# Output projection of the mixture layers in plain fp32, scaling by halves of the batches, and newly drawn orders of parts

## What was changed

The output weights are no longer split into a high and a low part: the pieces of the split cover the other weights alone, 584 columns each where they had 712. Y_hi and Y_lo give way to one fp32 tensor Y, copied by ScalarE (m_y_kept), and m_out multiplies it with the weights as they were loaded, in one plain fp32 matmul where three fp32r ones stood. The scaling, the turn, the copy and the wait of m_out go by halves of two batches; before, the scaling went in one piece and the turn and the copy by halves of the 256 columns. VectorE's m_y_low is gone. The two lists of MIX_ORDER are other permutations, and a few numbers of SLOT and ROWS_B differ by up to 1.9.

```diff
-PIECE = MIX_WORDS // PIECES
+PIECE = KT * MIX_COLS // PIECES
...
 MIX_ORDER = {
     0: (
...
-        "variance 3", "invert 3", "gated 3", "scale 3", "x 2", "between 3", "turn 3", "y_low 3", "out 3",
-        "y_high 3", "x 3",
+        "scale 3", "invert 3", "out 2", "x 2", "between 3", "turn 3", "out 3", "y_kept 3", "x 3",
...
-        "square 3", "invert 3", "gated 3", "root 3", "y_high 3", "y_low 3", "scale 3", "x 3", "out 3",
+        "x 2", "total 3", "turn 3", "variance 3", "square 3", "gated 3", "invert 3", "root 3", "scale 3",
+        "y_kept 3", "out 3", "x 3",
...
 SLOT = {
-    "norm": -43.1, "turn": -38.9, "latent": (-32.7, -32.8, -29.2), "keys": -24.4, "ct": -24.2, "swap": -5.2,
-    "swap_sin": -5.7, "query": -8.2, "cos": -7.5, "q_sum": -4.95, "high": -3.1, "low": -3.0,
...
+    "norm": -42.6, "turn": -38.8, "latent": (-32.7, -32.8, -29.2), "keys": -24.0, "ct": -22.3, "swap": -5.2,
+    "swap_sin": -5.7, "query": -8.3, "cos": -7.5, "q_sum": -5.95, "high": -3.2, "low": -3.0,
...
+            m["Y"] = al("Y", [P, KT, SEQ])
...
                 elif step == "m_turn":
...
-                    q.wait_ge(*y_made.after(w, c))
-                    for f in range(KT):
-                        kb = free_bank(step, w, c, f)
-                        for l in range(BATCH):
-                            last = e.transpose(bank[kb][:, l * P:(l + 1) * P], M["yy"][:, l, f * P:(f + 1) * P],
-                                               ident_f[:, :])
-                        last.then_inc(y_turned.next(w, c, f), 1)
+                    for half in range(2):
+                        q.wait_ge(*y_made.after(w, c, half))
+                        kb = free_bank(step, w, c, half)
+                        for f in range(KT):
+                            for a in range(2):
+                                last = e.transpose(bank[kb][:, (2 * f + a) * P:(2 * f + a + 1) * P],
+                                                   M["yy"][:, 2 * half + a, f * P:(f + 1) * P], ident_f[:, :])
+                        last.then_inc(y_turned.next(w, c, half), 1)
                 elif step == "m_out":
                     w, c = k
-                    q.wait_ge(*y_low.after(w, c, 1))
                     for half in range(2):
+                        q.wait_ge(*y_kept.after(w, c, half))
                         kb = free_bank(step, w, c, half)
                         for a in range(2):
                             cols = slice((2 * half + a) * P, (2 * half + a + 1) * P)
                             for kt in range(KT):
-                                last = three_pass(bank[kb][:, a * DM:(a + 1) * DM], Y_hi[:, kt, cols],
-                                                  Y_lo[:, kt, cols], mix_out_w(OP_hi)[:, kt, :],
-                                                  mix_out_w(OP_lo)[:, kt, :], kt == 0, kt == KT - 1)
+                                last = e.matmul(bank[kb][:, a * DM:(a + 1) * DM], M["Y"][:, kt, cols],
+                                                mix_out_w(raw)[:, kt, :], start=(kt == 0), stop=(kt == KT - 1))
                         last.then_inc(m_out_made.next(w, c, half), 1)
...
-                elif step == "m_y_high":
...
+                elif step == "m_y_kept":
+                    w, c = k
+                    for half in range(2):
+                        kb = bank_of[("m_turn", w, c, half)][0]
                         if c:
-                            q.wait_ge(*m_out_made.after(w, c - 1, 1))
-                        q.wait_ge(*y_turned.after(w, c, f))
-                        copy(Y_hi[:, f, :], bank[kb][:, :]).then_inc(y_high.next(w, c, f), 1)
+                            q.wait_ge(*m_out_made.after(w, c - 1, half))
+                        q.wait_ge(*y_turned.after(w, c, half))
+                        copy(M["Y"][:, :, 2 * P * half:2 * P * half + 2 * P],
+                             bank[kb][:, :].rearrange("p (f n) -> p f n", f=KT)).then_inc(y_kept.next(w, c, half), 1)
...
-                elif step == "m_y_low":
-                    w, c = k
-                    for f in range(KT):
-                        kb = bank_of[("m_turn", w, c, f)][0]
-                        q.wait_ge(*y_high.after(w, c, f))
-                        remainder(Y_lo[:, f, :], bank[kb][:, :], Y_hi[:, f, :]).then_inc(y_low.next(w, c, f), 1)
...
                     q.wait_ge(*gate_done.after(w, c))
-                    e.tensor_tensor(yh, yh, M["inv_dev"][:, :, :].rearrange("p l h -> p (l h)").unsqueeze(2)
-                                    .to_broadcast([P, BATCH * MIX_H, MIX_HDV]), ALU.mult).then_inc(
-                                        y_made.next(w, c), 1)
-                    full_rows = y_made.after(w, c)
+                    for half in range(2):
+                        rows = slice(2 * half, 2 * half + 2)
+                        yh = M["yy"][:, rows, :].rearrange("p l (h d) -> p (l h) d", d=MIX_HDV)
+                        e.tensor_tensor(yh, yh, M["inv_dev"][:, rows, :].rearrange("p l h -> p (l h)").unsqueeze(2)
+                                        .to_broadcast([P, 2 * MIX_H, MIX_HDV]), ALU.mult).then_inc(
+                                            y_made.next(w, c, half), 1)
+                    full_rows = y_made.after(w, c, 1)
```

More of the change, by code:

```diff
@@ L95 @@
 SLOT = {
-    "norm": -43.1, "turn": -38.9, "latent": (-32.7, -32.8, -29.2), "keys": -24.4, "ct": -24.2, "swap": -5.2,
-    "swap_sin": -5.7, "query": -8.2, "cos": -7.5, "q_sum": -4.95, "high": -3.1, "low": -3.0,
-    "scores": (0.0, 0.0, 0.0, 0.0), "max": (0.4, -0.3, 0.2, 0.1), "exp": (1.1, 0.6, 0.6, 1.4),
-    "inverse": (2.3, 1.3, 2.1, 3.0), "scale": (3.7, 2.6, 2.1, 1.6), "turnp": (7.3, 6.6, 7.6, 6.2),
-    "pt": (7.4, 6.0, 7.3, 6.4), "values": 16.5, "u_hi": 16.7, "u_lo": 16.8, "out": (21.7, 26.9),
+    "norm": -42.6, "turn": -38.8, "latent": (-32.7, -32.8, -29.2), "keys": -24.0, "ct": -22.3, "swap": -5.2,
+    "swap_sin": -5.7, "query": -8.3, "cos": -7.5, "q_sum": -5.95, "high": -3.2, "low": -3.0,
+    "scores": (0.0, 0.0, 0.0, 0.0), "max": (0.4, -0.4, 0.2, 0.1), "exp": (1.1, 0.6, 0.6, 1.4),
+    "inverse": (2.3, 1.3, 2.1, 3.0), "scale": (3.7, 2.6, 2.1, 1.7), "turnp": (7.3, 6.6, 7.6, 6.2),
+    "pt": (7.4, 6.0, 7.3, 6.4), "values": 16.6, "u_hi": 16.6, "u_lo": 16.7, "out": (21.7, 27.2),
     "x": (23.1, 27.7),
 }
-ROWS_B = {"deviate": 4.5, "norm": 5.5, "turn_in": (8.0, 10.5), "taps": (8.1, 10.6), "tanh": 11.0, "act": 12.0, "round": 18.5, "rest": 19.5}
+ROWS_B = {"deviate": 4.5, "norm": 5.5, "turn_in": (8.0, 10.5), "taps": (8.1, 10.6), "tanh": 11.0, "act": 12.0, "round": 19.0, "rest": 19.5}
 IDLE_TURNS = {0: 18, 1: 24, 3: 60}
@@ L429, in hybrid_program @@
         in_m2.close()
-        Y_hi, Y_lo = (t[:, MIX_WORDS:MIX_WORDS + KT * SEQ].rearrange("p (k n) -> p k n", k=KT)
-                      for t in (OP_hi, OP_lo))
         def of_op(a, z, pattern, **kw):
@@ L535, in hybrid_program @@
                                "m_dev_inverted", "m_y_made"))
-        y_turned, y_high, y_low, m_out_made, m_x_added = (
-            tally(n) for n in ("m_y_turned", "m_y_high", "m_y_low", "m_out_made", "m_x_added"))
+        y_turned, y_kept, m_out_made, m_x_added = (
+            tally(n) for n in ("m_y_turned", "m_y_kept", "m_out_made", "m_x_added"))
         absorbed, abs_kept, bw_high, bw_split, v_absorbed, n_high, n_low = (
@@ L765, in hybrid_program @@
             elif step == "m_scale":
-                y_made.expect(*k)
+                for half in range(2):
+                    y_made.expect(*k, half)
             elif step == "m_turn":
-                for f in range(KT):
-                    take((step, *k, f), 2 + f, y_low, *k, f)
-                    y_turned.expect(*k, f)
-            elif step == "m_y_high":
-                for f in range(KT):
-                    y_high.expect(*k, f)
-            elif step == "m_y_low":
-                for f in range(KT):
-                    y_low.expect(*k, f)
+                for half in range(2):
+                    take((step, *k, half), 2 + half, y_kept, *k, half)
+                    y_turned.expect(*k, half)
+            elif step == "m_y_kept":
+                for half in range(2):
+                    y_kept.expect(*k, half)
             elif step == "m_out":
@@ L1859, in _ @@
                     if c:
-                        q.wait_ge(*y_made.after(w, c - 1))
+                        q.wait_ge(*y_made.after(w, c - 1, 1))
                     q.wait_ge(*dev_made.after(w, c))
                     e.reciprocal(M["inv_dev"][:, :, :], M["dev"][:, :, :]).then_inc(dev_inverted.next(w, c), 1)
-                elif step == "m_y_low":
-                    w, c = k
-                    for f in range(KT):
-                        kb = bank_of[("m_turn", w, c, f)][0]
-                        q.wait_ge(*y_high.after(w, c, f))
-                        remainder(Y_lo[:, f, :], bank[kb][:, :], Y_hi[:, f, :]).then_inc(y_low.next(w, c, f), 1)
                 elif step == "m_x":
@@ L2100, in _ @@
                     w, c = k
```

(8 more changed lines are left out.)

## The computation

```python
def _L0_ffn_ref(x, conv_w, Wq, Wk, Wv, Wg, router_w, Wout):
    ...
    o = jnp.einsum('bhlm,bhmd->bhld', qk, v)
    o = o.transpose(0, 2, 1, 3)
    mu = jnp.mean(o, axis=-1, keepdims=True)
    var = jnp.var(o, axis=-1, keepdims=True)
    o = (o - mu) / jnp.sqrt(var + EPS)
    out = jax.nn.silu(g) * o.reshape(b, l, d)
    out = out @ Wout
    return jnp.transpose(out, (1, 0, 2))
x = x + _L0_attn_a_ref(_layernorm(x, axis=-1), ...)
x = x + _L0_ffn_ref(_layernorm(x, axis=-1), ...)
x = x + _L0_attn_b_ref(_layernorm(x, axis=-1), ...)
x = x + _L0_ffn_ref(_layernorm(x, axis=-1), ...)
```

## Where the time went without the edit

| | before |
|---|---|
| median of 3 runs | 1315.42 us (1314.96 to 1316.02) |
| the profiled execution | 1314.51 us, span 1312.7 us |
| TensorE busy | 1223.0 us, 93% |
| weight loads of TensorE (overlap it) | 1076.2 us, 82% |
| VectorE busy | 948.0 us, 72% |
| ScalarE busy | 860.7 us, 66% |
| GpSimd busy | 622.7 us, 47% |
| chain that ended last | TensorE 78%, VectorE 12%, ScalarE 6%, GpSimd 1% |

### Its profile

The page is one execution under the profiler, slowest core; times in us unless marked ns, Lnnn a source line. Parts: engine busy times, 40 slices in busy tenths (PEclk is TensorE's granted clock), DMA queues, the critical chain, the costliest instruction groups (busy, mean ns, idle before and its releaser), DMA issues.

```text
span 1312.7 us, 23463 instructions
## 1 busy us (share of the span) xinstructions
PE 1223.0 (93%) x8006; PEld 1076.2 (82%) x8006; DVE 948.0 (72%) x2867; ACT 860.7 (66%) x2452; POOL 622.7 (47%) x678
## 2 busy tenths in 40 slices
PE   4899999999999999999997975899999999999896
PEld 3789999999999999999886864688878878877786
DVE  5776666666666666666675786788888888886784
ACT  3666666666666666666566742678778778788451
POOL 1734425344253442532342543466657667676353
PEclk9999999999999999999999996899999999999997
DMA  4000000000000000010002120000000000000001
GB/s 147 1 33 1 33 1 1 33 1 33 1 1 33 1 33 1 1 33 1 1 1 68 41 75 31 19 2 20 1 1 20 1 1 20 1 1 1 1 17 49
DMA packets 17592, 25.06 MB, mean 19 GB/s; under 512 B 6209, under 2 KB 13505, under 8 KB 16577
## 3 DMA queue, kind: packets, MB, share of 16 engines
q1 hardware_dynamic: 17472, 23.55, 5.9%
HBM read 19.09 MB, written 2.10 MB: 16 GB/s over the span
## 4 chain that ended last, share of the span: by engine, by line
PE 78%; DVE 12%; ACT 6%; issue 2%; POOL 1%; DMA 0%; POOLq 0%; DVEq 0%; ACTq 0%
PE bank L960 20%; PE bank L962 19%; PE bank L961 19%; PE bank L976 9%; PE bank L1234 5%; DVE xn L1549 1%; DVE stats L1541 1%; DVE bank L1619 1%; ACT a_probs L1308 1%; PE bank L1195 1%; PE bank L1053 1%; PE bank L1031 1%; PE bank L1196 1%; PE bank L1207 1%; DVE OP_lo L1553 1%
## 5 line engine op out<-in xcount | busy, mean ns | idle before, releaser
L2012 POOL TENSOR_TENSOR a_probs<-a_probs,a_rinv 128x128 f32<-128x128 f32 (+3 forms) x256 | 184.4, 721 | 394.2 <-DVE a_rinv L1626 394.2
L1619 DVE CUSTOM_DVE_ANT_0 bank<-bank,mask 128x128 f32<-128x128 f32 (+3 forms) x512 | 249.3, 487 | 48.4 <-PE bank L962 48.1
L1308 ACT ACTIVATE a_probs<-bank,a_negmax 128x128 f32<-128x128 f32 (+3 forms) x256 | 135.1, 528 | 168.2 <-DVE a_negmax L1619 168.2
L2012 POOL TENSOR_TENSOR b_probs<-b_probs,b_rinv 128x256 f32<-128x256 f32 (+2 forms) x192 | 157.2, 829 | 110.3 <-DVE b_rinv L1626 105.5
L1308 ACT ACTIVATE b_probs<-bank,b_negmax 128x128 f32<-128x128 f32 (+3 forms) x256 | 136.7, 534 | 19.8 <-DVE b_negmax L1619 18.1
L1256 ACT ACTIVATE a_PTh<-bank 128x384 fp32r<-128x384 f32 (+2 forms) x256 | 105.2, 411 | 27.0 <-PE bank L976 26.7
L1553 DVE TENSOR_TENSOR a_PTl<-bank,a_PTh 128x384 fp32r<-128x384 f32 (+2 forms) x256 | 115.9, 453 | 9.0 <-ACT a_PTh L1256 0.5
L976 PE MATMUL bank<-ident_f,a_probs 128*128 128x128 f32 x640 | 111.7, 273 | 6.6 <-DVE a_PTl L1553 6.5
L1256 ACT ACTIVATE b_PT<-bank 128x256 f32<-128x256 f32 (+3 forms) x256 | 98.3, 441 | 24.9 <-PE bank L976 24.8
L960 PE MATMUL bank<-OP_hi,a_W_hi 128*128 128x512 f32 x256 | 107.2, 419 | 4.0 <-DVE a_Vl L1553 2.5
L962 PE MATMUL bank<-OP_hi,a_W_lo 128*128 128x512 f32 x256 | 102.3, 400 | 0.0
(11 more groups left out here) (214 smaller groups left out, 4055.4 us busy)
## 6 DMA issues: line engine op xcount, KB each, us to landing
raw<-wa SPq DMA_DIRECT2D x7, 1024.0 KB, 4.7
X<-x SPq DMA_DIRECT2D x4, 512.0 KB, 7.0
b_wo<-wout_b SPq DMA_DIRECT2D x4, 512.0 KB, 4.4
out<-X SPq DMA_DIRECT2D x16, 128.0 KB, 1.8
raw<-wa SPq DMA_DIRECT2D x4, 256.0 KB, 5.8
b_qbt<-wqb_t SPq DMA_DIRECT2D x8, 128.0 KB, 2.6
b_wqraw<-wqb_pe SPq DMA_DIRECT2D x8, 128.0 KB, 4.7
OP_hi<-OP_hi SPq DMA_DIRECT2D x8, 128.0 KB, 2.3
```

The source lines that it names most:

```text
L1308: e.activation(probs_of(w, n, i), bank[kb][:, 0:cols], ACT.Exp, bias=negmax[:, n % 8, i:i + 1], scale=-1.0, accum_out=rowsum[:, n % 8, i:i ...
L1619: e.tensor_tensor_reduce(s_ap, s_ap, mask[:, SEQ - cols:SEQ], (-SCALE_A, -SCALE_B)[w], 3.0e38, ALU.add, ALU.min, (a_negmax, b_negmax)[w][: ...
L2012: e.tensor_tensor(pr, pr, (a_rinv, b_rinv)[w][:, n % 8, i:i + 1].to_broadcast([P, cols]), ALU.mult).then_inc(normed[w].next(n, i), 1)
```

## On the chip

The kernel now needs 0.99% less time.

| | before | after |
|---|---|---|
| median | 1315.49 us (1314.96 to 1316.02, 4 runs) | 1302.53 us (1301.56 to 1303.39, 4 runs) |
| ratio, 95% interval | | 0.9901 (0.9888 to 0.9913) |
| the profiled execution | 1314.51 us, span 1312.7 | 1303.22 us, span 1301.4 |

A forecast was written before the change was run, and what follows sets the result against it. With no single engine full, chains of dependent steps set the time, above all behind the last chunks. Gains of 2.5 us (second mixture's tail), about 1 (first mixture's end) and 1 (inside) made -4.5, from 1315.4 to 1311 us, range 1306 to 1317.

The forecast's parts named there:

- The price of plain fp32 on TensorE: In the eight output steps, eight products each: about +0.6 us a step, +5 us of TensorE in all, at full clock.
- VectorE's relief of 8 us: Inside the mixtures: VectorE's 8 us less work meets about 4 us more on TensorE, for 1 us gained.
- the end of the first mixture: Last chunk of the first mixture, product at the full clock: about 1 us gained.
- the tail of the second mixture: Last chunk: product starts 2.25 us earlier; gain about 4 us at full clock, 0.7 at half clock, counted as 2.5.
- VectorE as not full: In both mixtures no engine was called full: VectorE busy 83.1 of 112 us in the first, 68.0 of 97 in the second.
- 1.29 us of path: In the last chunk, everything was taken as on the path, including VectorE's remainder of 1.29 us, which goes away.
- 7 us for a plain fp32 product at half clock: Last chunk's product: 7 us at half clock, against 3.6 at full clock and 5.5 for the old 24 passes at half clock.
- Its way to a slower kernel: Last three chunks' products fall on half clock and redrawn orders lose a few waits: 1319 us; slower by over 0.2%: 0.15.
- the 1.7 us a product: In the last three chunks, each plain fp32 product at half clock costs 1.7 us more than three passes.
- The redrawn order: In the mixtures: no term in the sum; named only as losing a few waits in the case of 1319 us.

## Review

### Why the prediction was too small

The direction was right, with 13 us where 4.5 were forecast. The main cause of the gain is that VectorE's remainder left the stage between turn and product. In a kernel with the new order, the halves and three passes kept, leaving out the remainder alone took the time from 1309.3 to 1299.1 us, 10.1 us for work of 16 x 0.68 = 11 us on VectorE. The plain fp32 product, which makes the remainder needless, then cost 3.4 us; before these two, the work by halves had given 4.0 and the new order about 2. By these steps the first mixture changed by -2.7 (order), -1.3 (halves), -5.0 (no remainder) and +0.6 us (plain fp32), the second by +1.6, -3.2, -5.1 and +2.7.

- The price of plain fp32 on TensorE was forecast as 0.6 us for each of eight products and measured as 0.59 (3.62 against 3.03 us at the full clock). The Trainium skill, page FP8 and Floating Point Precision, section TensorE Precision Notes, says that a true fp32 product makes four passes through the array. The trace agrees in direction: a matmul of 256 columns shows as two records that start 0.22 us apart, against three 0.12 us apart, and the product takes 1.19 times as long where four passes for three would make 1.33. On the whole time plain fp32 cost 3.4 us of a possible 4.7.

- The step that failed: inside the mixtures VectorE's relief of 8 us was set against some 4 us more on TensorE, for 1 us gained, and the end of the first mixture was put down as 1 us. The runs showed 10.1 us for the missing remainder and 3.4 us for plain fp32, 6.7 us net, of which only 0.1 fell in the tail of the second mixture. The first mixture as a whole shortened by 8.5 us. From the scaling of its last chunk to its last sum with X it gained 3.5 us (10.75 to 7.27), and 2.7 of these are the remainder: with three passes that stretch took 9.52 us with it and 6.82 without, the product 5.34 and 3.82. The ends of the two mixtures together gave 7.5 of the 12.5 us that the mixtures gained in the profiles, where 3.5 were forecast, and what lies inside them 5.0 where 1 was.

- The forecast took VectorE as not full, from 83 busy us of 112. That is a mean over a start in which it has little to do and a later part in which it has few gaps. The windows view of the kernel before shows it; VectorE is the third busy figure, after TensorE and its weight loads:

```profile
711.76:721.76 10.00, 7.21 (x42) 6.87 (x43) 4.09 (x9) 8.18 (x20) 0.00 (x0) 1.00 0.07 15
...
741.76:751.76 10.00, 8.51 (x52) 7.92 (x53) 9.69 (x22) 7.89 (x17) 5.43 (x3) 1.00 0.01 2
...
771.76:781.76 10.00, 8.30 (x68) 7.31 (x67) 9.55 (x20) 5.90 (x11) 7.33 (x6) 1.00 0.00 0
781.76:791.76 10.00, 1.32 (x7) 1.35 (x8) 7.92 (x19) 1.68 (x3) 5.42 (x4) 0.63 0.47 131
```

  In the last of these windows TensorE was busy for 1.3 us while VectorE worked for 7.9.

- In that part a remainder can cost twice. It takes its own 1.3 us of a chunk from the queue that others wait for, and it can wait in that queue itself. The view of waits for TensorE in the kernel before, from 762 to 802 us (line waited for, us in total, times, longest), has two long ones:

```profile
PE bank L1125 <- DVE X L1875: 10.4, 1, 10.4
PE bank L960 <- DVE OP_lo L1553: 3.8, 1, 3.8
```

  The first is a turn that waited until VectorE came to a sum whose product had been ready since 780.1 us; the sum began at 789.6. This wait is not mainly the remainder's: with the new last stage under the old order it was still 9.4 us, and with the new order alone 7.2. The second is a product that waited for its remainder, and it went with the remainder: under the old order the product then started 1.83 us behind its turn and not 5.72. Of the eight chunks of the kernel before, it is the only one whose remainder stood more than 1 us behind its copy.

- How the 10 us part between VectorE's time and the product's wait is only partly shown. With idle work of the remainder's length on VectorE, which held nothing else up, the profile's first mixture was 3.9 us longer than in the changed kernel, its second mixture no longer, and the whole kernel 1.4 us slower. So VectorE's time is a good part of it in the first mixture, and a remainder's length of it costs nothing in the second. There the product's own wait is seen: with three passes and remainder put back under the new order, the product of the second chunk waited 3.33 us for a remainder that had stood 8 us in the queue, and then ran 5.49 us at half clock. In the kernel before, that remainder did not wait and the product took 3.03 us; the new order had brought this wait.

- The tail of the second mixture, from the start of the last scaling to the last sum with X, was put down as 4 us at the full clock, 0.7 at half clock, and 2.5 on the scales. It was 3.97 us (10.24 to 6.27): the product ran at the full clock, which the forecast had left open. But too much of the credit was given to the remainder, 1.29 us of path. With three passes the same tail took 6.40 us with the remainder and 5.69 without, so it was worth 0.7 us, and plain fp32 took 0.6 back. The halves did the rest, by the earlier turn and by the clock: under the new order they brought the tail from 10.02 to 6.40 us, with the product at 3.12 us and not 5.05. With the scaling alone in one piece the changed kernel's tail took 8.83 us, and the product 5.41. The forecast's 7 us for a plain fp32 product at half clock was never seen, as none of them ran at it from start to end; the slowest of any run took 5.80. Its way to a slower kernel, products at half clock, came up in part (4.47, 4.19 and 5.59 us among the changed kernel's eight) and was outweighed; the 1.7 us a product that it named there does not fit its own 7 against 5.5.

- The clock was left out of the sum but for that tail. Of the eight products of the kernel before, three ran 5.49 us each at half clock where 3.03 us is the full clock's: 7.4 us. The eight together took 31.8 us before and 32.4 in the changed kernel. In between stand two steps that cancel: with the new order and the halves three passes took 32.3 us with the remainder and 27.9 without, and plain fp32 brought them back to 32.4. So the missing remainder paid for TensorE's dearer work in TensorE's own clock, and on top of that gave its own time and waits. The Trainium skill, page TensorE: Matmul & The Clock Gate, section What's actually happening, says that the gate knows a half-rate and a full-rate state and goes by how busy the engine has been; the trace agrees, with granted clocks of 0.50 and 1.00 in stretches of these kernels, and the slow products of the kernel before behind pauses of TensorE of 1.6 to 4.4 us; one product behind a pause of 1.6 us ran at the full clock all the same.

- The redrawn order was given no term. In the whole that was right in size: alone it made 2 us, and with the new stage under the old order the kernel took 1303.2 us against 1302.5. That is in part luck, as by stage the order does more: alone it gave 2.7 us in the first mixture and lost 1.6 in the second, and under the new stage 3.6 and 2.5.

What stays open: the 10 us of the remainder were measured with the new order, in a list that was drawn up without it, so its places there were mine; another place might have cost less. Under the old order the whole new stage gave 11.7 us by its ratio, and its parts were not run one by one. If the halves gave 4.0 us there too, which is an estimate, 7.7 are left for the remainder less plain fp32, near the 6.7 measured under the new order; so the main cause does not hang on the order, but its size may. The split by stage rests on single profiles, in which attention B alone strays by 1.4 us. Idle work of 15.9 us in place of 10.2 made the kernel 6.7 us slower still, so from which amount on VectorE's time counts in full was not found.

### What to carry to other kernels

When an operation between two products goes, price it by the queue that it stood in: its own time where that engine has few gaps, and the time that it stood waiting there, read in windows of 10 us and not in the mean of a stage. Dearer work on TensorE can be the cheaper way when it takes another engine's work out from between two products: here it cost 3.4 us and saved 10.1. The clock belongs in the sum, since a product behind a pause may run at half clock. For that reason splitting the last elementwise step in two was worth more than half of that step here: 2.6 us in the tail, where half of the step is 1.0 us.

### What the runs showed of the hardware

A VectorE difference with both inputs in SBUF, 128x512, took 1.03 us on average and up to 1.99, where one that read a bank and SBUF took 0.68, and a sum over one SBUF tensor 0.68 as well. The changed kernel with sixteen such differences added as idle work shows the spread; each line of its timeline holds two of them:

```profile
1250.89 2.59 DVE L1862 TENSOR_TENSOR OP_lo<-m_Y 128x512 fp32r<-128x512 f32 x2
...
1279.66 1.28 DVE L1862 TENSOR_TENSOR OP_lo<-m_Y 128x512 fp32r<-128x512 f32 x2
```

The Trainium skill, page GPSIMD Engine Reference, section Specifications, says that GpSimd shares its interfaces to SBUF with VectorE and contends with VectorE instructions that have two SBUF inputs. The trace agrees. The six of the sixteen differences that took 1.10 to 1.99 us all started while GpSimd worked on tensors in SBUF, and the five that met no GpSimd work took 0.68 or 0.69. Two that had started ahead of the GpSimd instruction took 0.68 and 0.69 although it began during them; there it was GpSimd's instruction that took 1.8 us, where in the run with the idle sums it took 1.5. The sums over one SBUF tensor took 0.65 to 0.69 us whether GpSimd worked or not.
